# A two-layer spectral and LSTM graph network in f32: how the bias, the relu and the layer norm statistics of the spectral layer are computed

## The edit

relu(a + b1) is written as max(a, -b1) + b1. VectorE takes the maximum on the way out of PSUM, in one operation, and ScalarE's relu is gone. The + b1 that is left out passes through the two products as a constant, rowsum(U) times (b1 W2): one extra TensorE product makes b1 W2, and it is added to b2 before the product with the row sums. Those biases are added to xs by GpSimd, chunk by chunk, in place, as soon as Ub2 is there (16 operations of 128 x 512), and no longer by VectorE after the layer. VectorE's loop is unrolled, and the statistics of a pair come after the next pair's max operations. The two row sums of U are one operation, and three small operations for the second layer's biases move behind the first pair's max operations.

```diff
--- before.py
+++ after.py
@@ -192,6 +192,9 @@
         G = sb("G", [P, T, B * D])
         W1s, W2s, Wg0s, Wg1s = (sb(n, [P, P]) for n in ("W1s", "W2s", "Wg0s", "Wg1s"))
         b1_bc = sb("b1_bc", [P, D])
+        b1_col = sb("b1_col", [P, 1])
+        minus_b1 = sb("minus_b1", [P, D])
+        b12 = sb("b12", [P, D])
         b2_bc = sb("b2_bc", [P, D])
         bg0_bc = sb("bg0_bc", [P, D])
         bg1_col = sb("bg1_col", [P, 1])
@@ -337,6 +340,8 @@
                              "Wn_ready, Wn_saved, X_ready, X_saved, VT_ready, VT_saved, B_ready, B_saved, QT_ready, "
                              "QT_saved").split(", ")]
         partner_ready = sem("partner_ready")
+        biased_ready = sem("biased_ready")
+        b1W2_ready = sem("b1W2_ready")
         taken_ready = [sem(f"taken_ready{i}") for i in range(2)]
         sums_ready = sem("sums_ready")
         fix_ready = sem("fix_ready")
@@ -427,7 +432,7 @@
 
         MS_ROUND = blocks_done(BLOCKS)
 
-        W_LOADS = 8
+        W_LOADS = 9
         CONSTS = 8 + POINTS
         ALL_CONSTS = CONSTS + 1
 
@@ -464,6 +469,7 @@
                 sp.dma_start(dst[:], src).then_inc(w_loaded, 16)
             sp.dma_start(b1_bc[:], b1.partition_broadcast(P)).then_inc(w_loaded, 16)
             sp.dma_start(b2_bc[:], b2.partition_broadcast(P)).then_inc(w_loaded, 16)
+            sp.dma_start(b1_col[:], b1.rearrange("(p o) -> p o", o=1)).then_inc(w_loaded, 16)
             sp.dma_start(bg0_bc[:], bg0.partition_broadcast(P)).then_inc(w_loaded, 16)
             sp.dma_start(bg1_col[:], bg1.rearrange("(p o) -> p o", o=1)).then_inc(w_loaded, 16)
             for w_, (src, bsrc) in enumerate(((Wih, bih), (Whh, bhh))):
@@ -572,6 +578,14 @@
                                             channel_multiplier=-1).then_inc(SM_ready, 1)
             pool.wait_ge(QT_saved, 1)
             nc.gpsimd.tensor_scalar(S[:], I_, -3.0, None, ALU.mult).then_inc(minus_ready, 1)
+
+            pool.wait_ge(Ub2_ready, 2)
+            pool.wait_ge(xst_ready, T * CHUNKS)
+            for c in range(CHUNKS):
+                for t in range(T):
+                    here = xs[:, t, c * CW:(c + 1) * CW].rearrange("p (c d) -> p c d", c=C)
+                    nc.gpsimd.tensor_tensor(here, here, Ub2[:, t, :].unsqueeze(1).to_broadcast([P, C, D]),
+                                            ALU.add).then_inc(biased_ready, 1)
 
         @block.scalar
         def _(act):
@@ -704,10 +718,6 @@
 
 
             with act.Fori(0, PAIRS) as i:
-                for s in range(2):
-                    for t in range(T):
-                        act.wait_ge(aggb_ready, 1 + (i * 2 + s) * T + t + 1)
-                        nc.scalar.activation(rls[s][:, t, :], rls[s][:, t, :], ACT.Relu).then_inc(relu_ready, 1)
                 for s in range(2):
                     for t in range(T):
                         act.wait_ge(ur_ready, (i * 2 + s) * T + t + 1)
@@ -1015,6 +1025,9 @@
                 ins = nc.tensor.matmul(banks[6][:, 0:N], ones[:], msk[:, t, :], start=(t == 0), stop=(t == T - 1))
             ins.then_inc(srow_ready, 1)
 
+            pe.wait_ge(w_loaded, 16 * W_LOADS)
+            nc.tensor.matmul(banks[7][:, 0:D], b1_col[:].to_broadcast([P, P]), W2s[:], start=True,
+                             stop=True).then_inc(b1W2_ready, 1)
             pe.wait_ge(U_saved, 2)
 
             with pe.Fori(0, PAIRS) as i:
@@ -1028,7 +1041,7 @@
                         ins.then_inc(agg_ready, 1)
                 pe.wait_ge(y_used, 1 + i * (2 * T))
                 for s in range(2):
-                    pe.wait_ge(relu_ready, (i * 2 + s + 1) * T)
+                    pe.wait_ge(aggb_ready, 1 + (i * 2 + s + 1) * T)
                     for b in range(C):
                         o = banks[4 * s + 2 + b // 2][:, b % 2 * N:(b % 2 + 1) * N]
                         for k in range(T):
@@ -1739,16 +1752,30 @@
                             srow[:].unsqueeze(1).to_broadcast([P, T, N]), ALU.mult).then_inc(U_saved, 2)
 
             net = Chain(dve, net_link)
+            dve.wait_ge(w_loaded, 16 * W_LOADS)
+            net.post(V.tensor_scalar(minus_b1[:], b1_bc[:], -1.0, None, ALU.mult))
+            dve.wait_ge(b1W2_ready, 1)
+            net.post(V.tensor_tensor(b12[:], b2_bc[:], banks[7][:, 0:D], ALU.add))
             dve.wait_ge(U_saved, 2)
-            dve.wait_ge(w_loaded, 16 * W_LOADS)
+            net(V.tensor_reduce(rsumU[:], U[:], AX_X, ALU.add))
             for t in range(T):
-                net(V.tensor_reduce(rsumU[:, t:t + 1], U[:, t, :], AX_X, ALU.add))
-                net(V.tensor_scalar(Ub2[:, t, :], b2_bc[:], rsumU[:, t:t + 1], None, ALU.mult))
+                V.tensor_scalar(Ub2[:, t, :], b12[:], rsumU[:, t:t + 1], None, ALU.mult).then_inc(Ub2_ready, 1)
+
+            def bias_and_relu(i):
+
+                for s in range(2):
+                    for t in range(T):
+                        dve.wait_ge(agg_ready, (i * 2 + s) * T + t + 1)
+                        V.tensor_tensor(rls[s][:, t, :].rearrange("p (c d) -> p c d", c=C),
+                                        banks[4 * s + t][:, :].rearrange("p (c d) -> p c d", c=C),
+                                        minus_b1[:].unsqueeze(1).to_broadcast([P, C, D]), ALU.max).then_inc(aggb_ready, 1)
+
+            bias_and_relu(0)
+            for t in range(T):
                 net(V.tensor_reduce(rsum_col[:, t:t + 1], adj_sb[:, t, :], AX_X, ALU.add))
                 net(V.tensor_scalar(h1_bias[:, t, :], bg0_bc[:], rsum_col[:, t:t + 1], None, ALU.mult))
             dve.wait_ge(rsum_saved, 2)
             net(V.tensor_scalar(h2_bias[:], rsum_bc[:], bg1_col[:, 0:1], None, ALU.mult))
-            before = net.n
 
             def stats(chain, c, xw=xw):
 
@@ -1771,23 +1798,20 @@
                 return tile.unsqueeze(1).to_broadcast([P, C, D])
 
             STATS = 2 * T * C + T + 1
-            with dve.Fori(0, PAIRS) as i:
+            for i in range(PAIRS):
+                if i > 0:
+                    bias_and_relu(i)
+                    for s in range(2):
+                        stats(net, (i - 1) * 2 + s, xw1[s])
                 for s in range(2):
                     for t in range(T):
-                        dve.wait_ge(agg_ready, (i * 2 + s) * T + t + 1)
-                        V.tensor_tensor(rls[s][:, t, :].rearrange("p (c d) -> p c d", c=C),
-                                        banks[4 * s + t][:, :].rearrange("p (c d) -> p c d", c=C),
-                                        over_batches(b1_bc[:]), ALU.add).then_inc(aggb_ready, 1)
-                for s in range(2):
-                    net = Chain(dve, net_link, before + (i * 2 + s) * (T + STATS))
-                    for t in range(T):
                         dve.wait_ge(y_ready, (i * 2 + s) * T + t + 1)
-                        here = xs[:, t, bass.ds(i * (2 * CW) + s * CW, CW)]
+                        dve.wait_ge(biased_ready, (i * 2 + s) * T + t + 1)
+                        here = xs[:, t, bass.ds((i * 2 + s) * CW, CW)]
                         V.tensor_tensor(xw1[s][:, t, :], here, banks[4 * s + 2 + t][:, :], ALU.add).then_inc(y_used, 1)
-                        dve.wait_ge(y_used, 1 + (i * 2 + s) * T + t + 1)
-                        here = xw1[s][:, t, :].rearrange("p (c d) -> p c d", c=C)
-                        net(V.tensor_tensor(here, here, over_batches(Ub2[:, t, :]), ALU.add))
-                    stats(net, i * 2 + s, xw1[s])
+                dve.wait_ge(y_used, 1 + (i + 1) * 2 * T)
+            for s in range(2):
+                stats(net, (PAIRS - 1) * 2 + s, xw1[s])
             V.tensor_copy(sm[:, 0:1], sm[:, 1:2]).then_inc(x1_stats, 1)
             dve.wait_ge(x1_root, 1)
             fin = Chain(dve, fin_link)
```

## The program it belongs to

```python
def spectral(features, A, W1, b1, W2, b2):
    deg = jnp.sum(A, axis=0) + jnp.sum(A, axis=1) - jnp.diagonal(A)
    d_inv_sqrt = jnp.where(deg > 0, jax.lax.rsqrt(deg), 0.0)
    L_norm = d_inv_sqrt[:, None] * (jnp.diag(deg) - A) * d_inv_sqrt[None, :]
    _, U = jnp.linalg.eigh(L_norm)
    agg = jnp.einsum('mn,bnd->bmd', U.T, features)
    h = jax.nn.relu(agg @ W1 + b1)
    out = h @ W2 + b2
    return jnp.einsum('nm,bmd->bnd', U, out)

x = layernorm(x + spectral(x, adj, W1, b1, W2, b2))
x = layernorm(x + graph_lstm(x, adj, ...))   # untouched by the change
```

## The kernel as it stood

| what | value |
| --- | --- |
| time, median of 3 runs (lowest to highest) | 2052.32 us (2051.45 to 2052.97) |
| time of the profiled execution | 2051.54 us |
| its span in the profile | 2049.8 us |
| TensorE matmul busy | 1398.0 us (68%) |
| VectorE busy | 1534.6 us (75%) |
| ScalarE busy | 732.8 us (36%) |
| GpSimd busy | 191.4 us (9%) |
| chain of work that ended last, by engine | DVE 54%, PE 35%, issue 6%, ACT 4% |
| spectral loop, first U^T G to last statistics | 1448.45 to 1555.8 us of the span |

### Profiler output for the unedited kernel

The page is one execution under the profiler, slowest core; times in us unless marked ns, Lnnn a source line. Parts: engine busy times, 40 slices in busy tenths (PEclk is TensorE's granted clock), DMA queues, the critical chain, the costliest instruction groups (busy, mean ns, idle before and its releaser), DMA issues.

```text
span 2049.8 us, 26859 instructions
## 1 busy us (share of the span) xinstructions
PE 1398.0 (68%) x5344; PEld 1082.4 (53%) x5344; DVE 1534.6 (75%) x9536; ACT 732.8 (36%) x2122; POOL 191.4 (9%) x855
## 2 busy tenths in 40 slices
PE   4777777777877767777761332024875989898984
PEld 4666666666666666666650232013554474656653
DVE  5887887887887888887879999999456454454545
ACT  2333333333333333333322233324112555555545
POOL 2111111111111111111121000000000000000000
PEclk7555555555555555555555556558887999999997
DMA  5000000000000000000000000000000000000002
GB/s 138 1 1 1 1 1 1 1 1 1 1 1 1 1 1 1 1 1 1 1 1 0 0 1 1 0 1 0 0 0 0 0 1 0 0 0 0 0 0 82
DMA packets 13209, 12.60 MB, mean 6 GB/s; under 512 B 624, under 2 KB 10000, under 8 KB 13072
## 3 DMA queue, kind: packets, MB, share of 16 engines
q1 hardware_dynamic: 13072, 11.23, 2.0%
HBM read 7.03 MB, written 4.19 MB: 5 GB/s over the span
## 4 chain that ended last, share of the span: by engine, by line
DVE 54%; PE 35%; issue 6%; ACT 4%; DVEq 1%; POOL 0%; ACTq 0%; POOLq 0%
PE bank L1052 14%; PE bank L846 8%; DVE rowD L1419 3%; DVE wk L1256 3%; PE bank L805 3%; PE bank L1061 3%; DVE AE L1285 3%; DVE sc L1275 2%; DVE q L1433 2%; DVE xst L1213 2%; DVE sc L1182 2%; DVE sc L1239 2%; PE bank L1035 2%; DVE sc L1302 2%; DVE sc L1270 2%
## 5 line engine op out<-in xcount | busy, mean ns | idle before, releaser
L805 PE MATMUL bank<-ident,AE 128*128 128x128 f32 x383 | 148.4, 457 | 209.5 <-DVE AE L1285 200.6
L856 PE MATMUL bank<-AE,yc 128*128 128x2 f32 x764 | 203.7, 360 | 29.6 <-DVE yc L1213 13.5
L602 ACT ACTIVATE v_raw<-I_tile,AE,NB 128x1 f32<-128x1 f32 x382 | 133.7, 381 | 237.5 <-DVE NB L1189 237.5
L856 PEld LDWEIGHTS bank<-AE,yc 128*128 128x128 f32 x764 | 181.8, 318 | 64.3 <-DVE yc L1213 44.1
L846 PEld LDWEIGHTS bank<-AE 128*128 128x128 f32 x764 | 182.5, 319 | 58.9 <-DVE AE L1323 58.9
L595 ACT ACTIVATE sc<-sc 128x1 f32<-128x1 f32 x254 | 51.5, 203 | 432.0 <-DVE sc L1239 432.0
L846 PE MATMUL bank<-AE 128*128 128x2 f32 (+31 forms) x764 | 198.8, 382 | 8.6
L805 PEld LDWEIGHTS bank<-ident,AE 128*128 128x128 f32 x383 | 60.2, 198 | 231.1 <-DVE AE L1285 222.1
L939 PE MATMUL bank<-dx,pair_bf 128*128 128x448 bf16 (+1 forms) x54 | 26.1, 483 | 219.8 <-DVE dx L1385 219.8
L1199 DVE CUSTOM_DVE_ANT_0 xst<-AE,bank 128x256 f32<-128x256 f32 (+7 forms) x382 | 115.0, 326 | 55.7 <-PE bank L805 52.2
L860 PE MATMUL bank<-yc,I_tile 128*128 128x1 f32 x508 | 146.2, 357 | 12.6
(11 more groups left out here) (493 smaller groups left out, 3267.1 us busy)
## 6 DMA issues: line engine op xcount, KB each, us to landing
out_dram<-xs SPq DMA_DIRECT2D x16, 256.0 KB, 3.2
adj_sb<-in_adj_dram SPq DMA_DIRECT2D x1, 256.0 KB, 2.9
b_bc<-in_L_gnn_b_dram SPq DMA_DIRECT2D x2, 64.0 KB, 2.9
W1s<-in_L_gnn_W_dram SPq DMA_DIRECT2D x1, 64.0 KB, 2.5
W2s<-in_L_gnn_W_dram SPq DMA_DIRECT2D x1, 64.0 KB, 2.4
Wg0s<-in_L_gnn_Wg_dram SPq DMA_DIRECT2D x1, 64.0 KB, 2.2
Wg1s<-in_L_gnn_Wg_dram SPq DMA_DIRECT2D x1, 64.0 KB, 2.1
bg_bc<-in_L_gnn_bg_dram SPq DMA_DIRECT2D x1, 64.0 KB, 3.4
```

Source lines behind the costliest of these rows:

```text
L602: ins = nc.scalar.activation(v_raw[odd][:, t:t + 1], I_[:, t, lead:lead + 1], ACT.Identity, bias=AE[:, t, here_a(j):here_a(j) + 1], scale=nb)
L805: ins = nc.tensor.transpose(banks[j % 2][:, t * P:(t + 1) * P], AE[:, t, here_a(j):here_a(j) + 1].to_broadcast([P, P]), ident[:])
L856: ins = nc.tensor.matmul(banks[odd][:, N:N + 2], yc[odd][:, 0, t:t + 1].to_broadcast([P, P]), AE[:, t, place:place + 2], start=(t == t0), ...
```

## Forecast, written ahead of the run

TensorE was taken to bound the spectral loop: 4 x 17.44 = 69.8 us from 1448.45, plus 8.2 us, ends at 1526.4 in place of 1555.8, 29.4 us less. Forecast 2023 us, range 2019 to 2029.

## Timing with the edit

Faster: a run takes 1.5% less time than it did.

The changed kernel takes 2020.62 us (median of 5 runs, 2017.48 to 2022.95) against 2051.97 us (5 runs, 2051.45 to 2052.97): 31.4 us less, ratio 0.9847 with an interval of [0.9833, 0.986]. The profiled execution's span is 2018.8 us, 31.0 us under that of before.

A forecast was written before the change was run, and what follows sets the result against it.

The forecast's parts named there:

- TensorE bounds the loop once nothing holds it: Spectral loop: every turn runs as the first does, 17.44 us at the full granted clock, 4 x 17.44 = 69.8 us.
- The way to the other side: Spectral loop: no full clock over four turns without a stop; at half clock about 2075 us; chance of slower 0.02.
- the rest of the kernel stays as it is: After the spectral loop: what follows is unchanged and begins from the same kind of gap of TensorE.
- VectorE isn't short of time, only late: Spectral loop, later turns: VectorE, busy 14.28 of 25.85 us, reaches the next bias additions only after both chunks' statistics.
- GpSimd's additions stay off the path: Spectral loop: about 1.45 us each, 5.8 us per turn, 23 us in all; first needed some 14 us after possible start.
- The tail: After the loop's four turns: last addition and two chunks of statistics, 0.7 + 7.5 = 8.2 us, in place of 10.60.
- The term that was mis-sized: Statistics in the spectral loop: 3.8 us per chunk, fitting beside the products with U; two chunks, 7.5 us, in the tail.

## Review

### Why the prediction was right, and which terms were off

The main cause of the gain is that TensorE no longer stops, and moving the statistics in VectorE's list is enough for that. Before, TensorE stood still for 6.57 us in the second turn, ahead of the products with U, because VectorE handled the statistics of both chunks before it took the next turn's U^T G out of PSUM; the 16 matmuls behind the stop ran slower too, 5.38 us instead of 3.62. With the statistics behind those evictions, and with nothing else of the change but the unrolled loop, TensorE doesn't stop at all, a turn takes 17.35 us instead of 25.85 to 27.03, and the kernel takes 2023.6 us: 29.1 of the 31.4 us. The loop shrinks by 28.21 of 30.68 us. The unrolling alone gave 7.0 us of that, so the order on top of it is worth 21.2 us. The order isn't the only way there: with the old order and all the rest of the change the stop was still 1.24 us in the last two turns and 2.75 us in the second, but the loop was 23.4 us shorter than before and the kernel took 2028.43 us.

- The step that TensorE bounds the loop once nothing holds it, and every turn then runs like the first: right. Forecast 4 x 17.44 = 69.8 us, measured 69.48 us, with a granted clock of 1.00 in all four. The way to the other side, that the full clock isn't granted without a stop, didn't come. That the rest of the kernel stays as it is was right too: 493.6 us before and after.
- That VectorE isn't short of time, only late, because the statistics stand ahead of what TensorE waits for: right. With its full 14.28 us per turn left in place, and the relu on ScalarE, the turn was 17.34 us.
- That GpSimd's additions stay off the path: right. They took 1.23 us each (forecast 1.45 us), 19.70 us in all. They do slow VectorE while they run: the product for the second layer's h2_bias took 1.25 us beside them and 0.35 us with the additions back on VectorE. In the changed kernel VectorE had idle time behind that product, 3.85 us of it, and the additions end before the first statistics. With the statistics put back ahead of the next pair's max operations, the slowing cost 1.5 us once.
- The tail, from the end of the fourth turn to the end of the last statistics, was forecast at 8.2 us and is 7.35 us (1517.64 to 1524.99). The term that was mis-sized is the statistics, taken at 3.8 us per chunk from the kernel before; they take 3.23 us. The step that is missing from the forecast is the unrolled loop: it removes gaps between VectorE's instructions at equal busy times. Alone, with the old order, the unrolling shortened the spectral loop from 107.74 to 100.77 us and gave 2042.56 us, a part of the change that the forecast didn't weigh. In the sum it hardly shows, because the new order removes the same stop: from the first U^T G to the end of the last statistics the gain was forecast at 29.4 us and is 30.5 us.

This overlap is the point that a sum over parts hides. Unrolling alone takes 7.0 us off the loop; the one-operation relu and GpSimd's additions on top of it take another 16.5 us in the old order (84.31 us); the new order then adds only 7.2 us. Taken the other way round, the order with the unrolling gives 28.2 us, and the relu 0.0 and GpSimd 2.5 us. What the relu and GpSimd's additions are worth one without the other in the old order wasn't measured. With the old order the stop is a race, VectorE's list against 7 us of U^T G products, and time taken off the list shortens the stop; once the list comes in first, such time counts for nothing but the tail.

On the slowed product: the Trainium skill, page "SBUF — State Buffer", section "Who interferes with whom", says that a DVE operation in a mode that uses the port pair shared with GpSimd, which `tensor_scalar` can enter, is blocked while a GpSimd operation holds that pair, and that `tensor_reduce` on trn2 never contends. The trace agrees: beside GpSimd's additions the tensor_scalar for h2_bias took 1.25 us instead of 0.35, while the two row sums of adj just ahead of it took 0.41 and 0.42 us, as with GpSimd idle. The max operations, with one input in PSUM and one in SBUF, took 0.69 us there as later.

### What to carry to other kernels

When an engine has slack on average and another still waits for it, look at what stands in its list ahead of the awaited instruction, and move what nobody waits for behind it; do this before lightening the list, since the gains overlap. Here only what stood behind the last product of the loop was then worth shortening, and there moving additions to an idle engine paid 2.5 us. If GpSimd works beside VectorE, compare the durations of VectorE's operations with and without it: the max operations out of PSUM stayed at 0.69 us, and a tensor_scalar went from 0.35 to 1.25 us.

### What the runs showed of the hardware that was not expected

- A short stop didn't cost TensorE its clock, longer ones did. With the old order and the rest of the change, the 16 matmuls behind a stop of 1.24 us took 3.72 us, nearly as without one (3.62 us), and the turn's granted clock was 1.00, the 2.4 GHz level. In the turn before, behind a stop of 2.75 us, they took 5.41 us, and the turn's clock was 0.92. Behind 6.57 us, in the kernel before, they took 5.38 us, the first 3 us of them at a granted clock of 0.50, which is the 1.2 GHz level. The loss on top of the stop doesn't grow with the stop: 1.8 us behind 2.75 and 6.57 us, but 2.62 and 3.05 us behind the two stops of 6.30 us in the kernel before (the matmuls took 6.24 and 6.67 us), and 1.8 to 2.6 us behind the three of 4.76 us with the loop unrolled alone.
- A loop on VectorE isn't free even when its bodies are long. With equal busy times, the way from one chunk's statistics to the next turn's first eviction took 4.36 us in the loop and 3.24 us unrolled. Two of the gaps sat ahead of instructions that address a tile by the loop's counter, 0.50 us ahead of the copy into xs and 0.17 us ahead of the write of the results, and 0.56 us ahead of the first instruction of the next turn. The unrolling changes the addresses, the counts that are waited for and the branch at once, and no run here tells these apart.
